# One of two one-hot tiles of a counting loop is written by GpSimd instead of VectorE

**Profiler page.** One profiled execution on the slowest core, in us unless ns is written; L12 is line 12 of the kernel. 1 busy time (PEld: TensorE's weight loads), 2 busy tenths in 40 slices (PEclk: granted clock), 3 DMA queues, 4 the chain that ended last, 5 costly groups with the idle time before them and its releaser, 6 DMA issues. The chain is left out here.

```text
span 6873.1 us, 80279 instructions
## 1 busy us (share of the span) xinstructions
PE 5417.9 (79%) x25439; PEld 3468.5 (50%) x25439; DVE 3275.9 (48%) x6745; ACT 1927.1 (28%) x3629; POOL 2635.6 (38%) x2761
## 2 busy tenths in 40 slices
PE   6788886658888899983898838898889877777776
PEld 1366554446666677750555714444444444444443
DVE  9633333335555445452444527666666652222222
ACT  0133333323333333330111102434444422112111
POOL 0244440015444444445554041222222015666665
PEclk9877787669999899986555568888878757777777
DMA  1266565446666455542443123333333222222221
GB/s 28 66 188 188 183 186 134 123 114 169 162 166 168 124 134 140 134 105 52 92 91 83 53 62 83 80 75 77 80 73 79 54 51 51 52 52 51 52 51 27
DMA packets 1226440, 675.62 MB, mean 98 GB/s; under 512 B 1009462, under 2 KB 1042509, under 8 KB 1226024
## 3 DMA queue, kind: packets, MB, share of 16 engines
q1 hardware_dynamic: 1138216, 582.13, 31.8%
q0 software_dynamic: 87808, 88.36, 7.0%
HBM read 410.58 MB, written 262.23 MB: 98 GB/s over the span
## 5 line engine op out<-in xcount | busy, mean ns | idle before, releaser
L1003 DVE TENSOR_REDUCE n_power<-n_square 128x8 f32<-128x512 f32 x392 | 268.9, 686 | 1293.2 <-ACT n_square L978 809.4
L2147 POOL DMA_INDIRECT r_got<-x_table,slot_idx x392 | 377.5, 963 | 1241.8 <-DVE r_rows L2340 963.4
L1315 POOL DMA_INDIRECT a_got<-node_table,src_idx x392 | 370.7, 946 | 820.3 <-POOLq L1141 457.0
L1039 POOL DMA_INDIRECT o_rows<-in_x_dram,dst_idx x392 | 372.2, 950 | 653.7 <-DVE o_rooted L1115 281.5
L1496 POOL DMA_INDIRECT b_rows<-h_table,slot_idx x392 | 369.6, 943 | 436.3 <-PE b_rows_t L1539 307.3
L978 ACT ACTIVATE n_square<-n_sum_t 128x512 f32<-128x512 f32 x392 | 234.1, 597 | 1060.7 <-remote 422.2
L2463 POOL DMA_INDIRECT out_dram<-s_res,put_out x392 | 390.0, 995 | 343.4 <-DVE s_res L1253 221.3
L2455 POOL DMA_INDIRECT m_rows<-x_table,slot_idx x392 | 376.7, 961 | 363.0 <-POOLq L2137 243.9
L1938 POOL DMA_INDIRECT t_got<-x_table,slot_idx x392 | 372.2, 950 | 369.9 <-DVE t_rows L2056 218.6
L2590 DVE TENSOR_TENSOR_SCAN m_both<-m_keep,m_both,m_rows_t 128x512 f32<-128x512 bf16 x97 | 124.2, 1280 | 808.3 <-remote 450.8
L2239 PE MATMUL r_source_t<-r_masked,rel_pair 64*128 64x512 f32 x980 | 485.6, 642 | 0.0
(11 more groups left out here) (386 smaller groups left out, 12707.7 us busy)
## 6 DMA issues: line engine op xcount, KB each, us to landing
n_rows<-x_table SPq DMA_DIRECT2D x294, 256.0 KB
x_table<-n_res SPq DMA_DIRECT2D x196, 256.0 KB
node_table<-n_wide SPq DMA_DIRECT2D x98, 272.0 KB
x_table<-n_res SPq DMA_DIRECT2D x98, 260.0 KB
h_table<-n_conv SPq DMA_DIRECT2D x98, 256.0 KB
x_table<-s_res SPq DMA_DIRECT2D x196, 128.0 KB
r_feats<-in_edge_attr_dram SPq DMA_DIRECT2D x390, 64.0 KB
n_rows<-in_x_dram SPq DMA_DIRECT2D x97, 256.0 KB
```

Source lines behind the costliest of these rows:

```text
L1039: nc.gpsimd.indirect_dma_start(out=rows[:, n % 4, t, :], out_offset=None, in_=x, in_offset=bass.IndirectOffsetOnAxis(ap=dst_idx[:, n * TIL ...
L1315: nc.gpsimd.indirect_dma_start(out=got[:, n % 4, t, :], out_offset=None, in_=node_table, in_offset=bass.IndirectOffsetOnAxis(ap=src_idx[:, ...
L2147: nc.gpsimd.indirect_dma_start(out=got[:, n % RING, t, :], out_offset=None, in_=x2_table, in_offset=bass.IndirectOffsetOnAxis(ap=slot_idx[ ...
```

**Starting point.**

| | value |
|---|---|
| time, median of 3 runs | 6882.54 us (6858.19 to 6886.0) |
| profiled execution, own time | 6875.26 us |
| its span | 6873.1 us |
| span before the counting loop | 0 to 63.3 us |
| counting loop | 63.3 to about 258.7 us |
| busy in the stretch 63.30 to 160.00 us (96.70 us) | PE 96.04, PE weight load 23.68, DVE 96.42, POOL 0.00 us |
| granted TensorE clock in that stretch | 1.00 |

**Task.**

```python
def gcn_conv(x, edge_index, W, b):
    src, dst = (edge_index[0], edge_index[1])
    deg = segment_sum(ones(src.shape[0]), dst, num_segments=n) + 1.0
    dinv = rsqrt(deg)
    h = x @ W
    msg = h[src] * (dinv[src] * dinv[dst])[:, None]
    agg = segment_sum(msg, dst, num_segments=n)
    return agg + h * (dinv * dinv)[:, None] + b
...
x = _layernorm(x + conv2(relu(conv1(x))))
x = _layernorm(x + attention(x))
x = _layernorm(x + relation_attention(x, edge_attr_64, edge_type_10))
x = _layernorm(x + message_passing(x, edge_attr_32))
```

**Patch.** GpSimd now writes `hot_p`, once its own setup is done and the places are known, with a semaphore of its own and the same wait on the ring of four. VectorE writes `hot_q` alone. TensorE waits for both semaphores. The block of VectorE's program is written ahead of the one of GpSimd in the source, so that the step number of `places` is known there; that is an order of the text, and each engine's other instructions are the same. The diff, without the moved lines:

```diff
-        hot_made, counted = sem("hot_made"), sem("counted")
+        hot_made, hot_p_made, counted = sem("hot_made"), sem("hot_p_made"), sem("counted")
...
             @block.vector
             def _(dve):
...
-                made["degrees"] = v.count
+                made["degrees"] = made["places"] = v.count
...
                 for k in range(COLS):
                     if k >= HOT:
                         dve.wait_ge(counted, k - HOT + 1)
-                    vec.tensor_scalar(hot_p[:, k % HOT, :], place_h[:, 0:P], dst_p[:, k:k + 1], None, ALU.is_equal).then_inc(hot_made, 1)
                     vec.tensor_scalar(hot_q[:, k % HOT, :], place_h[:, :], dst_q[:, k:k + 1], None, ALU.is_equal).then_inc(hot_made, 1)
...
             @block.gpsimd
             def _(pool):
...
+                pool.wait_ge(vector_steps, made["places"])
+                for k in range(COLS):
+                    if k >= HOT:
+                        pool.wait_ge(counted, k - HOT + 1)
+                    nc.gpsimd.tensor_scalar(hot_p[:, k % HOT, :], place_h[:, 0:P], dst_p[:, k:k + 1], None, ALU.is_equal).then_inc(hot_p_made, 1)
...
                 for k in range(COLS):
-                    pe.wait_ge(hot_made, 2 * (k + 1))
+                    pe.wait_ge(hot_made, k + 1)
+                    pe.wait_ge(hot_p_made, k + 1)
                     for h in range(2):
                         last = nc.tensor.matmul(count_t[h][:, :], hot_p[:, k % HOT, :], hot_q[:, k % HOT, h * HALF_COLS:(h + 1) * HALF_COLS],
                                                 start=(k == 0), stop=(k == COLS - 1))
```

More of the change, by code:

```diff
@@ L346, in build @@
         with nc.Block() as block:
[L347 to L365, removed]
             @block.vector
@@ L651, in _ @@
                 settle()
+            @block.gpsimd
+            def _(pool):
+                nc.gpsimd.memset(dst_c[:, :], NOWHERE).then_inc(cleared, 1)
+                nc.gpsimd.memset(prev_c[:, :], NOWHERE).then_inc(cleared, 1)
+                nc.gpsimd.memset(next_c[:, :], NOWHERE).then_inc(cleared, 1)
+                nc.gpsimd.memset(src_c[:, :], 0).then_inc(cleared, 1)
+                nc.gpsimd.memset(type_c[:, :], 0).then_inc(cleared, 1)
+                nc.gpsimd.memset(ident[:, :], 0.0).then_inc(ident_set, 1)
+                pool.wait_ge(ident_set, 1)
+                nc.gpsimd.affine_select(out=ident[:, :], in_=ident[:, :], compare_op=ALU.not_equal, fill=1.0,
+                                        base=0, pattern=[[-1, P]], channel_multiplier=1).then_inc(ident_set, 1)
+                nc.gpsimd.iota(edge_i[:, :], [[1, EDGE_BLOCK]], base=0, channel_multiplier=EDGE_BLOCK).then_inc(numbered, 1)
+                nc.gpsimd.iota(edge_ni[:, :], [[P, COLS]], base=0, channel_multiplier=1).then_inc(numbered, 1)
+                nc.gpsimd.iota(place_i[:, :], [[1, NODE_COLS]], base=0, channel_multiplier=0).then_inc(numbered, 1)
+                nc.gpsimd.iota(node_i[:, :], [[NODE_BLOCK, BLOCKS], [1, ROWS]], base=SLOTS, channel_multiplier=ROWS).then_inc(numbered, 1)
+                nc.gpsimd.memset(later[:, :], -1.0).then_inc(ident_set, 1)
+                pool.wait_ge(ident_set, 3)
+                nc.gpsimd.affine_select(out=later[:, :], in_=later[:, :], compare_op=ALU.is_ge, fill=0.0,
+                                        base=0, pattern=[[-1, P]], channel_multiplier=1).then_inc(ident_set, 1)
+                pool.wait_ge(vector_steps, made["places"])
[3 more added lines that the diff above has]
+                    nc.gpsimd.tensor_scalar(hot_p[:, k % HOT, :], place_h[:, 0:P], dst_p[:, k:k + 1], None, ALU.is_equal).then_inc(hot_p_made, 1)
             @block.sync
```

**After the run.** The kernel now needs 1.7% more time.

The changed kernel takes 6990.85 us (median of 8 runs, 6975.46 to 7008.17). The kernel before, run beside it, takes 6871.16 us (8 runs, 6858.19 to 6888.5). The ratio is 1.0168, with a 95% interval of 1.015 to 1.0186: slower by about 115 us by the ratio, by 119.7 us between the two medians. The profiled execution of the changed kernel has a span of 6985.5 us, 112.4 us more than before.

The account below looks back on a forecast made before the run. VectorE was taken to bound the counting loop at 0.49 us a column. Taking turns, 0.33 (hot_q) + 0.35 (GpSimd) + 0.04 (changing hands) gives 0.72 us, 0.23 more, 392 times, +90 us: 6972 us, between 6860 and 7100.

Parts of the forecast that it names:

- The place: Counting loop alone, about 195 us of 6873, all on the path: GpSimd's next-phase first gather stands idle until 274.24 us.
- The time: Whole kernel: 6972 us, between 6860 and 7100, +90 us; chance of slower by over 0.5% 0.70.
- GpSimd's comparison priced at 0.35 us: Counting loop: GpSimd's added 128-column operation costs near 0.35 us, after a select over 128x128 that took 352 ns.
- taking turns at 0.33 + 0.04 us: Counting loop, each column: GpSimd waits out hot_q's 0.33 us, plus an estimated 0.04 us for changing hands.
- The mechanism of the meeting: Counting loop: hot_q's stream, 2.4 half-precision columns a ns, keeps GpSimd out, so VectorE and GpSimd take turns.
- The rival: Counting loop: engines overlap, GpSimd sets 0.35 us a column, kernel 55 us sooner, about 6828 us; faster by over 0.5%: 0.17.

**Why the forecast of the time held and two of its terms did not.**

**Main cause.** The kernel became slower because GpSimd sets the pace of the counting loop. Its comparison of 128 columns takes 0.781 us there, where VectorE had taken 0.498 us (195.1 us over 392 columns) for both comparisons of a column. 0.283 us more, 392 times, makes 111 us, and the span grew by 112.4 us. Of this, 0.080 us a column, 31 us, is the comparison's own length: in a run in which VectorE wrote `hot_q` for the first four columns only and was then silent, GpSimd took 0.578 us, and the kernel was still slower than before by a ratio of 1.0057 (1.0031 to 1.0083). The larger part, 0.203 us a column or 80 us, is there only when VectorE writes `hot_q` beside it.

**The place.** The prediction put the whole change in the counting loop and on the path. It did arise there: the first gather of the next phase came 109.9 us later, of 112.4 us of span.

**The time.** 6972 us was forecast in a range of 6860 to 7100, and 6990.85 us was measured; the forecast difference was +90 us, the measured one about +115 us.

**The step that failed: GpSimd's comparison priced at 0.35 us.** The price was taken from a select over 128x128, recorded with 352 ns. A comparison of the same size takes 0.578 us start to start with VectorE silent. It was undersized by 0.23 us, and the select was the wrong neighbour: another operation, run once, read by its record and not by a spacing. The Trainium skill, "Perfetto Trace Analysis", section "GPSIMD Engine Instruction", advises to time GpSimd by the start-to-start spacing of consecutive instructions. The traces bear that out: the mean record was 601 ns with VectorE silent and 618 ns with VectorE reading from PSUM, at the same pace of 0.578 us.

**The step that was oversized: taking turns at 0.33 + 0.04 us.** The prediction let GpSimd wait for the whole of `hot_q`'s slot, 0.33 us, and added 0.04 us for changing hands. Measured, VectorE's `hot_q` adds 0.203 us to GpSimd's 0.578. The two errors go against each other (+0.23 and -0.17 us), which is why 0.72 us was forecast and 0.781 measured. The sum came out near by luck, through that balance.

**The mechanism of the meeting.** The prediction had the two engines shut each other out. That they hold each other up was right. When VectorE made both tiles itself and GpSimd only worked beside it on a tile that nobody reads, VectorE's column went from 0.50 to 0.67 us. When VectorE wrote half of `hot_q` and read its numbers as f32 from PSUM, GpSimd kept 0.578 us although VectorE was busy throughout; with the same half read as f16 from SBUF GpSimd took 0.600 us. The Trainium skill, "SBUF — State Buffer", section "Who interferes with whom", says that GpSimd and VectorE in a two-port mode share one pair of ports and that the second to come is blocked for the whole instruction of the first. The runs agree on who meets whom as far as they go: the PSUM source ended the loss of 0.022 us at half width, and at full width, where the loss is 0.203 us, it was not tried. They do not show whole instructions: one after the other, VectorE's 0.498 us and GpSimd's 0.578 us would have made 1.08 us a column with the unread tile, and 0.68 us were measured. In the changed kernel GpSimd alone paid: `hot_q` is recorded with 426 ns there and 428 before. From the Trainium skill, "VectorE: DVE Perf Modes", section "Side-by-side: where the cycles go for N=2048 bf16", with its four elements a cycle at 0.96 GHz, 784 columns stream in an estimated 0.204 us; that lies beside the 0.203 us that the changed kernel lost for each column. The likeness proves nothing: the same working gives an estimated 0.102 us for 392 columns, and 0.022 us were measured.

**The rival.** The prediction's strongest way to a faster kernel was that the engines overlap and GpSimd goes at 0.35 us a column, ending at 6828 us. The run with VectorE silent shows that this was never open: with nothing in its way GpSimd needs 0.578 us, more than the 0.498 us of VectorE before. Even a change without interference would have lost 31 us. The chance of 0.17 for a faster kernel rested on the price of the select.

**What to carry to other kernels.**

Before moving work to an idle engine, compare that engine's pace for the moved part alone with the full pace of the engine that is relieved: here the smaller of two comparisons took longer on GpSimd (0.578 us) than both took on VectorE (0.498 us). If VectorE runs fast 16-bit instructions from SBUF beside it, measure the pair together, because the meeting cost another 0.203 us a column. And where two engines meet once in each round of a loop, try what the order and spacing of the instructions give: one more VectorE instruction in each column made this loop faster, not slower (0.678 us in place of 0.781).

**What was not expected of the hardware.**

- The price of the meeting does not go by the work alone. One `hot_q` of 784 columns added 0.203 us to GpSimd's comparison, one of 392 columns added 0.022 us, and 784 plus 128 columns, run freely by VectorE, added 0.101 us. `hot_q` began 0.70, 0.10 and 0.43 us into a comparison of GpSimd in these three; that the place is the cause is likely but was not tested by itself.
- One instruction more on VectorE in each column, 128 numbers from PSUM, took 0.103 us off every column (0.781 to 0.678 us): about 40 us of 112. VectorE has no idle time then, and it shares the loss: its `hot_q` goes from 0.33 to 0.42 us, where in the changed kernel GpSimd bore all of it.
- Halving GpSimd's columns from 128 to 64 brought the loop from 0.781 to 0.417 us a column. Since 128 columns took GpSimd 0.578 us alone and 64 took 0.417 us at most, the part that does not go by the columns is at most an estimated 0.26 us (twice 0.417 less 0.578, if the rest goes by the columns).
